# The order of the sync queue's loads in the convolution stage of a three-layer block

**Profiler page.** One profiled execution on the slowest core, in us unless ns is written; L12 is line 12 of the kernel. 1 busy time (PEld: TensorE's weight loads), 2 busy tenths in 40 slices (PEclk: granted clock), 3 DMA queues, 4 the chain that ended last, 5 costly groups with the idle time before them and its releaser, 6 DMA issues.

```text
span 969.5 us, 24022 instructions
## 1 busy us (share of the span) xinstructions
PE 829.5 (86%) x8420; PEld 505.2 (52%) x8420; DVE 623.7 (64%) x1425; ACT 456.7 (47%) x894; POOL 411.0 (42%) x524
## 2 busy tenths in 40 slices
PE   4775699999999788979998877869989999999940
PEld 4544477777777665647777752223323333333430
DVE  0452487878787466753887956768756666667644
ACT  2042466666666434444554534634535555555520
POOL 0000255555545311100245555666676774444570
PEclk9975799999999879998998889989989999999985
DMA  7115300000000199000000041052133332232108
GB/s 195 55 54 123 65 9 11 8 11 8 11 8 5 54 341 328 6 2 3 11 18 19 20 65 31 24 78 44 36 57 54 57 58 46 43 48 34 20 3 260
DMA packets 156254, 56.29 MB, mean 58 GB/s; under 512 B 121103, under 2 KB 150617, under 8 KB 156176
## 3 DMA queue, kind: packets, MB, share of 16 engines
q1 hardware_dynamic: 142736, 45.69, 20.9%
q0 software_dynamic: 9088, 8.55, 2.7%
q10 hardware_dynamic: 4352, 1.05, 0.5%
HBM read 25.09 MB, written 28.51 MB: 55 GB/s over the span
## 4 chain that ended last, share of the span: by engine, by line
PE 35%; DVE 10%; issue 4%; POOL 3%; DMA 2%; ACT 1%; SPq 1%; ACTq 0%; DVEq 0%; POOLq 0%
PE bank L1352 17%; PE bank L1362 9%; PE bank L1292 2%; POOL chosen_out L1243 2%; PE bank L1370 2%; POOL slot_x L1233 1%; PE bank L1283 1%; DVE norm_T L1751 1%; PE bank L1265 1%; PE bank L1274 1%; PE bank L1301 1%; DVE av_og L1501 1%; DMA slot_x<-rows,slots 1%; ACT norm_T L1459 1%; DVE residual L1771 1%
## 5 line engine op out<-in xcount | busy, mean ns | idle before, releaser
L1352 PE MATMUL bank<-ex_xt,ex_w 64*114 64x512 f32 (+7 forms) x936 | 216.6, 587 | 27.0 <-DVE ex_xt L1696 13.2
L1751 DVE TENSOR_TENSOR norm_T<-norm_T,bank 114x512 f32<-114x512 f32 (+7 forms) x234 | 142.0, 630 | 100.4 <-ACT norm_T L1459 98.5
L1243 POOL DMA_INDIRECT chosen_out<-ex_out,ex_id x156 | 153.2, 982 | 118.0 <-DVE norm_T L1751 42.0
L1459 ACT ACTIVATE norm_T<-bank 114x512 f32<-114x512 f32 (+7 forms) x234 | 129.9, 558 | 93.4 <-PE bank L1352 92.2
L1233 POOL DMA_INDIRECT slot_x<-rows,slots x128 | 125.3, 979 | 111.3 <-issue 64.4
L1352 PEld LDWEIGHTS bank<-ex_xt,ex_w 64*114 64x114 f32 x936 | 76.6, 178 | 142.7 <-issue 105.2
L462 POOL TENSOR_TENSOR probs<-shifted,win_rden 128x512 f32<-128x512 f32 x64 | 66.8, 1044 | 103.3 <-DVE win_rden L656 96.7
L1362 PE MATMUL bank<-norm_T,ex_w 114*64 114x512 f32 (+7 forms) x468 | 101.9, 571 | 0.3 <-ACT ex_w L1446 0.3
L642 DVE TENSOR_REDUCE win_max<-ps_s 128x8 f32<-128x512 f32 x64 | 43.9, 686 | 35.8 <-PE ps_s L502 35.8
L1362 PEld LDWEIGHTS bank<-norm_T,ex_w 114*64 114x64 f32 x468 | 30.1, 138 | 67.9 <-issue 49.8
L1452 ACT ACTIVATE norm_T<-bank 128x512 f32<-128x512 f32 (+7 forms) x39 | 21.8, 559 | 79.9 <-PE bank L1362 79.9
(11 more groups left out here) (259 smaller groups left out, 1482.9 us busy)
## 6 DMA issues: line engine op xcount, KB each, us to landing
slot_x<-blank SPq DMA_DIRECT2D x1, 17028.0 KB, 56.3
ex_x<-slot_x SPq DMA_DIRECT2D x128, 64.0 KB
norm_T<-chosen_out SPq DMA_DIRECT2D x8, 512.0 KB, 7.0
w_in<-in_L_ffn_w_dram SPq DMA_DIRECT2D x24, 168.0 KB
chosen_out<-ex_out,ex_id POOLq DMA_INDIRECT x156, 2.2
wlocal_in<-in_L_conv_w_local_dram SPq DMA_DIRECT2D x2, 1152.0 KB, 7.4
norm_T<-in_x_dram SPq DMA_DIRECT2D x4, 512.0 KB, 8.8
residual<-in_x_dram SPq DMA_DIRECT2D x4, 512.0 KB, 7.6
```

What stands on the lines that cost most here:

```text
L1243: eng.indirect_dma_start(s.chosen_out[:, :], bass.IndirectOffsetOnAxis(ex_id[k % OUTS][0:depth(k), j:j + 1].bitcast(U32), 0), out[k % OUTS ...
L1352: eng.matmul(ps[b][0:HCHUNK, 0:width(k)], w13[par][halves(i), c * HCHUNK:(c + 1) * HCHUNK], xt[par][halves(i), 0:width(k)], start=True, st ...
L1459: eng.activation(act[c % DEEP][:, 0:width(k)], ps_1[c % DEEP][0:HCHUNK, 0:width(k)], ACT.Silu).then_inc(act_n, 1)
L1751: eng.tensor_tensor(h[par][:, c, 0:width(k)], act[c % DEEP][:, 0:width(k)], ps_3[c % deep3(k)][0:HCHUNK, 0:width(k)], ALU.mult).then_inc(h ...
```

**Timings so far.**

| | us |
|---|---|
| median of 3 runs | 971.08 |
| lowest, highest | 970.32, 974.22 |
| span of the profiled execution | 969.5 |
| TensorE busy | 829.5 (86%) |
| VectorE busy | 623.7 (64%) |
| ScalarE busy | 456.7 (47%) |
| GpSimd busy | 411.0 (42%) |

**Reference program.**

```
# layer 1: convolution and attention in 8 x 8 windows, on the group norm of x
q, k, v = conv1x1(gn(x), w_q), conv1x1(gn(x), w_k), conv1x1(gn(x), w_v)
attn    = softmax(q @ k.T * 32**-0.5)            # per window of 64 positions, 8 heads of 32
out     = attn @ v + conv3x3(v, w_local) + b_local
x       = x + conv1x1(out, w_out) + b_out
# layer 2: attention over the batch, gated; its scores are summed over all 256 positions
x       = x + axial_attention(layernorm(x), gamma, beta, Wq, Wk, Wv, Wg, bg, Wo, bo)
# layer 3: mixture of 8 experts, 2 chosen for each token, hidden width 682
x       = x + experts(layernorm(x), router_w, w1, w2, w3)
```

**Patch.** Only SP's list in conv_attention is put in another order. The two stagings without a wait come first, then the loop over the images with all the other stagings, then the four loads of the residual, then the 14 axial loads. No instruction is added or removed, and no other engine's list is touched.

```diff
             @block.sync
             def _(eng):
+                def stage(n, par):
+                    wait(eng, turned_n, n - 1)
+                    eng.dma_start(staged[par][:, :, :], s.xn[:, bass.ds(2 * n, 2), :]).then_inc(staged_n[par], 16)
+
+                def body(n, par, pair):
+                    if there(n + 2):
+                        stage(n + 2, par)
+
+                stage(0, 0)
+                stage(1, 1)
+                images(eng, body)
                 x = a["x"].rearrange("b (h4 r) c e -> b (h4 r c) e", r=1).rearrange("b (g q) e -> q b g e", q=4)
                 for q in range(4):
                     eng.dma_start(s.x1[q * BATCH:(q + 1) * BATCH, :, :], x[q]).then_inc(s.x1_in, 16)
-
-                def stage(n, par):
-                    wait(eng, turned_n, n - 1)
-                    eng.dma_start(staged[par][:, :, :], s.xn[:, bass.ds(2 * n, 2), :]).then_inc(staged_n[par], 16)
-
-                def body(n, par, pair):
-                    if there(n + 2):
-                        stage(n + 2, par)
-
-                stage(0, 0)
-                stage(1, 1)
                 axial_loads(eng, s, a)
-                images(eng, body)
```

More of the change, by code:

```diff
@@ L416, in _ @@
             def _(eng):
-                x = a["x"].rearrange("b (h4 r) c e -> b (h4 r c) e", r=1).rearrange("b (g q) e -> q b g e", q=4)
-                for q in range(4):
-                    eng.dma_start(s.x1[q * BATCH:(q + 1) * BATCH, :, :], x[q]).then_inc(s.x1_in, 16)
                 def stage(n, par):
@@ L430, in _ @@
                 stage(1, 1)
+                images(eng, body)
+                x = a["x"].rearrange("b (h4 r) c e -> b (h4 r c) e", r=1).rearrange("b (g q) e -> q b g e", q=4)
+                for q in range(4):
+                    eng.dma_start(s.x1[q * BATCH:(q + 1) * BATCH, :, :], x[q]).then_inc(s.x1_in, 16)
                 axial_loads(eng, s, a)
-                images(eng, body)
             @block.gpsimd
```

**Outcome.** The edit saved 1.2% of the run time.

The changed kernel takes 960.57 us (median of 4 runs, 959.29 to 961.33), against 971.25 us before. The ratio is 0.9883, with a 95% interval of 0.9858 to 0.9908: faster by 11.4 us by the ratio, 10.7 by the medians. The forecast was 959.6, with a range of 957.2 to 963.5.

A forecast was written before the change was run, and what follows sets the result against it. TensorE's 14.19 us wait for image 0's staging, behind the residual's loads, bounds the head; TensorE itself bounds the rest. Span 969.5 - 11.55 + 0 + 0.1 = 958.0 us, plus 1.6 to the median: 959.6 us, range 957.2 to 963.5.

The forecast's parts named there:

- Step 1: Convolution stage's opening: image 0 staged first, lands in 1.8 us, TensorE starts at 90.84 instead of 102.39; saves 11.55 us.
- The bounds of 1.8 and 6.1: Image 0's staging at the opening: landing between 1.8 us (median) and 6.1 (2 MB ahead), saving 11.55 down to 7.25.
- My sign that the longest landing would be near 1.8: Profile after, convolution stage: if right, the longest landing of all stagings is near 1.8 us.
- Step 2: Head of the convolution stage: TensorE's clock rise moves along with the work, so it adds 0 us.
- matmuls of over 500 ns past 97 us: Profile after, stage's head: such slow matmuls would show the forecast wrong about TensorE's clock.
- The case of the sooner clock: Head of the convolution stage: TensorE's clock rises sooner, 1.4 us less, 958.2 us; chance 0.07.
- My 1.41: Stage's head: the most an earlier clock rise could add, 0.46 us on image 0's transpose plus 0.95 on the right side.
- Step 3: Convolution stage's tail: residual and axial loads hidden behind TensorE's last three images, slack 12.7 and 26 us; cost 0.1 us.
- Late instruction pages: Stage's head: bare instruction fetches cost 1.8 to 3.2 us each, two give 963 to 966 us; chance 0.08.
- The uncovered tail: Stage's tail: moved loads slow the last three images by 10%, 0.7 us each, 961.7 us; chance 0.05.
- no effect: Stage's head: another input holds image 0, gain under 5 us, about 968 us; chance 0.03.
- the clock that stays low: From the stage's head: clock stays at 0.50, each image loses 5.5 us, four images give 981.5 us; chance 0.02.

The follow-up runs named there:

- second profile: The changed kernel timed and profiled once more with nothing altered; 960.58 us, ratio 0.9889 to the kernel before.
- the last kernel: Changed kernel with images 0 and 1 staged in the normalization stage and four extra matmuls behind each of experts 3 to 6 there; 958.87 us, ratio 0.9843 to before.

**Why the prediction was right.**

- **What bounds the head.** Right: TensorE waited for image 0, and that wait is what the change took. Moving other loads alone gave nothing (970.18 us), moving only the head gave nothing either (970.93 us).
- **Step 1, 11.55 us.** Mis-sized: 10.44 from the profile before to the first profile after. Of the 1.1 us missing, 0.3 is the stage opening later, which is scatter (88.0 to 89.9 over the profiles), and 0.8 the landing. I took the stagings' median of 1.8; at the opening it was 2.5 to 2.9 from issue to TensorE's start in all six profiles with that bare wait, with an instruction packet beside the staging each time. The bounds of 1.8 and 6.1 held it. My sign that the longest landing would be near 1.8 did not come: it was image 3's, 3.8, and harmless. The kernel that stages in the block before shows the rest of the price: 2.4 us more in the median.
- **Step 2, the clock, 0 us.** Mis-sized by chance: +1.1 us in the first profile, +0.5 in the second. I let the rise move with the work, to 95.7. It came at 99.1. Counted from the first transpose it was 2.3 us later than before, and about 1 us later in the second profile, and the work ran at half the clock for so much longer. The shorter wait was not the reason. One of my signs for being wrong, matmuls of over 500 ns past 97 us, did show (the scores up to 98.85), but the price was 1.1 us and not the 5.5 of a whole image. The case of the sooner clock did not come by itself, but the two kernels with extra matmuls at the head show its price: with the rise ahead of the first right side, O is 1.5 to 3.6 us shorter. My 1.41 came from an execution whose scores already ran at the full clock; where the rise is late, the scores and values are at the low one too, and there is more to get back.
- **Step 3, the tail, 0.1 us.** Right. The last 19.56 us are the same, though the DMA engines' share was 0.98 to 1.38 beside TensorE from 290 to 300 us, and the cover measured with 28 more loads is 11.6 us, against 12.7 before and 11.4 as I worked it out from the changed kernel's trace. SP's issuing was a little dearer than my sum, 17.6 us for the 18 loads (289.68 to 307.28) instead of 16.1.
- **The rivals.** Late instruction pages: I had them hold the engines, at 1.8 to 3.2 us each. TensorE was not seen to wait for its instructions; with image 0 staged in the block before, TensorE starts after 0.83 us. But a page moved beside the first staging and went with 0.6 to 1.0 us of lateness in its landing, which no term of mine had. I also wrote that the loop over the images branches out of the fetched pages. Its trace does not bear that out: from 150 to 200 us before and from 150 to 280 us after, only the stagings' queue moves anything. The uncovered tail, no effect, and the clock that stays low did not come. The Trainium skill, "DMA: Bandwidth & Descriptors", section "Queues, rings and completion order", has one queue's descriptors taken in ring order. The traces agree in the main: with nothing ahead on their queue, the 6.1 us went to 2.5 to 2.8. All of the 4.3 us, as I had it from that rule, did not go; the last 0.6 to 1.0 us are those of the packet on another queue.
- **The sum.** 10.44 - 1.1 - 0.07 = 9.3 us at the first axial matmul in the first profile after, 11.0 in the second (330.73 to 319.77), where the stage opened 1.0 us sooner than before; counted from the opening it is 9.6 and 10.0. The medians say 10.7 and 11.8 (971.25 to 960.57, 972.41 to 960.58), and the forecast was 11.5. The two errors of about 1 us both went the same way. That the span still came out at 957.5, with 958.0 forecast, is luck: the 2.7 us behind the first axial matmul, which go with the clock there, made them good.

**What to carry to other kernels.**

A queue that issues in order is a schedule: put first what an engine waits for at the opening, and put the loads for the next stage where no staging is queued behind them. Moving only half of them can give the gain back one image later. And price a chain of issues behind large transfers by the trace of such a chain, not by the single issue: the 18 loads cost 19.2 us of SP's time at the head and 17.6 at the tail, where 16.1 had been worked out, and 28 small ones 0.70 each instead of 0.61.

**What the runs showed of the hardware.**

- The stagings land 1.8 us after issue in the loop and in 1.9 and 2.1 in the block before. At the opening of the stage TensorE starts 2.5 to 2.9 us after the issue, whether or not another staging follows closely. Fifteen of the sixteen increments are in by 1.86 us there, and the last comes with an instruction packet beside it. The same shows at image 3: 3.85 us with such a packet, 1.8 without.
- TensorE's clock rose 4.9 to 7.5 us after the first transpose in profiles in which the work at the head was the same. In the last kernel it had been full up to the stage and fell at about 88.7, 1.1 us after that stage's first transpose had started; TensorE had idled 0.83 us before this transpose and 0.54 behind it.
- Over the 40 us from the first axial matmul the granted clock averages 0.73 or 0.74 in four profiles and 0.79 in eight, on the same instructions. The first four take 638.7 to 640.1 us from there to the end, and seven of the eight 634.3 to 636.6.
- Extra matmuls that nobody reads, in a wait that was there anyway, made the kernel faster: nine of them gave 956.37 us, the best median of all versions run here, against 960.58 for the changed kernel and 972.41 for the kernel before, timed beside it.
